# Two mixture-of-experts stages: the order and buffering of the weight split, the row loads and the activations

## The chip, the cores and the metric

One core of one Trainium2 chip runs the whole kernel as one program. The metric is the device time of an execution in microseconds; lower is better. A difference of 0.2% is about what a measurement of this kernel can tell from none.

## The reference

The input is x (4096 nodes, 128 features) and a sparse 4096 x 4096 adjacency. Four layers follow, each with a layer norm ahead and a residual add behind:

```python
x = x + gnn0(norm(x), adj)      # tanh-filtered graph product
x = x + ffn0(norm(x))           # shared expert + top 2 of 8 experts, gelu, F = 512, biases
x = x + gnn1(norm(x), adj)      # graph attention with 8 heads
x = x + ffn1(norm(x))           # top 2 of 8 experts, silu(x w1) * (x w3), H = 341, no biases
```

For each token of ffn0: softmax over 8 router logits, the two largest are kept and normalised, and `sum over the two of gate * (gelu(x W1[e] + b1[e]) W2[e] + b2[e])` is added to the shared expert's result. In ffn1 the same with `silu(x w1[e]) * (x w3[e])` ahead of w2[e]. The change touches ffn0 and ffn1 alone.

## The kernel before, in words

`sparse_ffn` is called twice from `network`: as stage 0 (ffn0, `shared` true, four hidden blocks of 128, B = 4) and as stage 1 (ffn1, three blocks of 128, 128 and 85, B = 3). Features lie on partitions, tokens along the free axis, in chunks of 512.

Each stage has a head: the router's logits, the top 2, and a slot for each of the 8192 token copies, so that the copies of an expert lie together in DRAM. POOL scatters the 4096 rows twice (L810, 2 x 32 indirect DMAs of 128 rows). Meanwhile stage 0 runs the shared expert over its 8 chunks (q = 0 to 7). Then come 23 tiles (TILES_MAX) of 512 slots, each with one expert's weights; FIRST is 8 in stage 0 and 0 in stage 1, and q = FIRST + n counts them.

The products keep fp32 accuracy by splitting each operand into a high part (rounded to fp32r) and a low part (the rest) and multiplying three times (PASSES). So every operand has two steps: a cast, and a subtraction. For tile n the five queues do this:

- SP: load_rows(n) (L611) brings the 512 slots, load_weights(n) (L601) the raw expert weights into `raw` (two buffers), and in stage 0 their biases (L604). L596 to L599 are its waits: `raw` must be free (w_low of tile n-2), and in stage 0, for the three bias slots, `y_taken` of tile n-3 must have come. load_rows stands ahead of load_weights and waits for the scatters of the tile that held the slot in the ring of six.
- POOL: take_w_high(n) (L798) casts raw to `wt[.., 0, ..]`; the scatters of results (L821, four indirect DMAs a tile) follow in the same loop: at iteration i the cast of tile i+1, then the scatters of tile i-3.
- ACT: take_x (L742) casts the turned input, gelu with bias (L776) or silu (L778) takes the up product out of PSUM to `hid`, take_high (L746) casts it, and in stage 1 take_y (L753) copies the down product.
- DVE: take_w_low (L946), take_x_low (L915), the product of stage 1 (L963), take_low (L921: hid less its high part), in stage 0 take_y (L932, which raises y_taken), and take_back (L941: the gate's product, which feeds the scatters).
- PE: expert_up(q) (L663), turn_in(q+1) (L646, transposes), expert_down(q-1) (L674), turn_back(q-2) (L685).

Every engine runs its queue in order. DVE's order within iteration q of stage 0 is y_t of q-2, take_back of q-3, w_low of q+1, hid_low of the blocks 0 to 2, xt_low of q+1, hid_low of block 3. In stage 1 it is take_back, w_low, product 0, product 1, hid_low 0, product 2, hid_low 1, xt_low, hid_low 2. PE can't start expert_up(q+1) before both w_low and xt_low of q+1. PE, ACT and DVE are each issued for tile q and meet only through semaphores; the third block of expert_up in stage 1 uses PSUM banks that the product of the first must have left.

After the last tile SP reads the scattered results back (L628), and PE and DVE add each token's two results to x. At the end of each stage POOL clears the stage's semaphores. The stage's two loads:

```python
if shared and n >= W_RING:
    sp.wait_ge(y_taken, FIRST + n - W_RING + 1)
...
for n in range(2, TILES_MAX):
    load_rows(n)
    load_weights(n)
```

## Time and profile before

| what | value |
|---|---|
| median of 3 runs | 2292.29 us (2291.56 to 2294.12) |
| profiled execution | 2289.38 us, of which the span from first to last instruction is 2287.6 us |
| PE busy | 1836.1 us (80%) |
| DVE busy | 1443.4 us (63%) |
| ACT busy | 1200.5 us (52%) |
| POOL busy | 539.1 us (24%) |
| stage 0 (ffn0): its 23 tiles | about 520 to 768 us of the span |
| stage 1 (ffn1): its 23 tiles | about 2058 to 2258 us of the span |
| mean granted TensorE clock | 0.88 of 2.4 GHz |

Times in rows are microseconds from the start of the span. The shares of the whole span say little about the two stages; what a part of them is worth is read from the timeline of a tile in the steady stretch: which engine is busy all through, or which wait ends last. Names of both stages are the same in the trace (`ffn_...`); the time tells them apart, and so does the second dimension of the weights (1024 in stage 0, 1066 in stage 1). Busy time of instructions that follow each other at once overlaps a little (a DVE instruction of 0.68 us has its successor start after 0.60).

### The profile page before, as it was taken

To read this page: it belongs to the slowest core of one execution; us is meant where nothing else is said; L and a number is where in the kernel's file an instruction comes from. 1 tells how busy PE (TensorE), PEld (TensorE's weight loads), DVE (VectorE), ACT (ScalarE), POOL (GpSimd) and SP (SyncE) were. 2 spreads that over 40 slices of the span, in tenths; PEclk is the share of its full clock that TensorE was granted. 3 is DMA by queue.
4 is the path that set the end of the run, shared out by engine and by line. 5 is a ranking of instruction groups with operands and counts; after the bars stand their busy time and mean duration, and the time that the engine had idled before them with its cause. 6 is when DMAs were issued, how large, how long until landed. Compare 5 with 4: busy or idle time off the path is not lost. (4 is left out here: it accounts for less than half of the span.)

```text
span 2287.6 us, 21844 instructions
## 1 busy us (share of the span) xinstructions
PE 1836.1 (80%) x7765; PEld 1038.6 (45%) x7765; DVE 1443.4 (63%) x1732; ACT 1200.5 (52%) x1353; POOL 539.1 (24%) x437
## 2 busy tenths in 40 slices
PE   7899996557877564299999999999999965208995
PEld 2444441435666413155555555555555521206774
DVE  2788883435555225677778977987798733207782
ACT  2344441444544014687777777777777721105551
POOL 0000000372666301100004000300130020474883
PEclk7999997787888766599999999999999986559997
DMA  2799980733333421600131013101210001824444
GB/s 110 220 306 307 301 263 5 97 77 80 107 100 101 133 77 56 219 28 26 45 100 49 31 45 100 49 31 54 82 49 31 26 23 46 96 76 116 135 133 134
DMA packets 175475, 232.32 MB, mean 102 GB/s; under 512 B 33029, under 2 KB 138757, under 8 KB 166277
## 3 DMA queue, kind: packets, MB, share of 16 engines
q1 hardware_dynamic: 165382, 210.31, 31.8%
q0 software_dynamic: 9984, 20.60, 3.1%
q8 instruction: 63, 1.03, 0.2%
q14 instruction: 46, 0.38, 0.1%
HBM read 168.72 MB, written 62.14 MB: 101 GB/s over the span
## 5 line engine op out<-in xcount | busy, mean ns | idle before, releaser
L1492 ACT ACTIVATE rows_masks<-rows_u,attn_big_gap 128x1024 fp8e4<-128x1024 f32 x640 | 681.6, 1139 | 142.1 <-PE rows_sel_ps L1372 136.2
L1372 PE MATMUL rows_sel_ps<-rows_masks,attn_vz 128*102 128x512 fp8e4 x2048 | 483.7, 382 | 30.4 <-DVE rows_masks L1551 30.4
L1372 PEld LDWEIGHTS rows_sel_ps<-rows_masks,attn_vz 128*102 128x102 bf16 x2048 | 254.5, 127 | 260.3 <-issue 77.8
L1551 DVE TENSOR_TENSOR rows_masks<-rows_masks,rows_edges 128x1024 int32<-128x1024 int32 x256 | 328.4, 1283 | 16.9 <-ACT rows_masks L1492 16.9
L1536 DVE TENSOR_SCALAR rows_masks<-rows_u,attn_gap 128x1024 fp8e4<-128x1024 f32 x384 | 296.2, 799 | 14.1 <-PE rows_sel_ps L1372 11.2
L1378 PE MATMUL rows_pair_ps<-rows_edges,attn_vz 128*102 128x512 fp8e4 x1024 | 257.6, 379 | 0.0
L821 POOL DMA_INDIRECT results<-ffn_y_rows,ffn_slot_rows x184 | 235.2, 1278 | 53.5 <-issue 50.0
L275 PE MATMUL graph_feat_ps<-graph_sim,graph_g 128*128 128x512 f32 x512 | 231.8, 596 | 5.0 <-ACT graph_sim L305 5.0
L663 PE MATMUL ffn_up_ps<-ffn_xt_high,ffn_wt 128*128 128x512 f32 (+1 forms) x460 | 183.2, 459 | 59.9 <-issue 48.9
L305 ACT ACTIVATE graph_sim<-graph_sim 128x2048 f32<-128x2048 f32 x64 | 122.4, 1913 | 157.7 <-DVE graph_sim L343 157.7
L1385 PE MATMUL rows_hole_ps<-rows_holes,attn_feats 128*128 128x512 fp8e4 x768 | 197.1, 379 | 0.0
L343 DVE SCALAR_TENSOR_TENSOR graph_sim<-graph_adj 128x2048 f32<-128x2048 f32 x64 | 146.5, 2290 | 48.2 <-PE graph_feat_ps L275 48.2
L1510 POOL TENSOR_TENSOR rows_absent<-rows_absent,rows_s 128x512 f32<-128x512 f32 x8 | 15.0, 1870 | 675.0 <-DMA rows_x<-x 675.0
L1378 PEld LDWEIGHTS rows_pair_ps<-rows_edges,attn_vz 128*102 128x102 bf16 x1024 | 130.2, 127 | 91.0
L946 DVE TENSOR_TENSOR ffn_wt<-ffn_raw,ffn_wt 128x1024 fp32r<-128x1024 f32 (+1 forms) x46 | 57.3, 1246 | 145.3 <-POOL ffn_wt L798 145.3
L810 POOL DMA_INDIRECT slots<-ffn_rows,ffn_slot_of x128 | 126.3, 987 | 91.6 <-DVE ffn_slot_of L891 53.5
L921 DVE TENSOR_TENSOR ffn_hid_low<-ffn_hid,ffn_hid_high 128x512 fp32r<-128x512 f32 (+1 forms) x193 | 128.6, 684 | 30.5 <-ACT ffn_hid_high L746 30.4
L275 PEld LDWEIGHTS graph_feat_ps<-graph_sim,graph_g 128*128 128x128 f32 x512 | 98.0, 192 | 106.9 <-issue 97.8
L663 PEld LDWEIGHTS ffn_up_ps<-ffn_xt_high,ffn_wt 128*128 128x128 f32 (+1 forms) x460 | 98.6, 214 | 100.0 <-issue 72.0
L646 PE MATMUL ffn_in_ps<-ffn_idwr,ffn_slot_rows 128*128 128x128 f32 x184 | 30.0, 290 | 120.7 <-DMA ffn_slot_rows<-slots 120.7
L776 ACT ACTIVATE ffn_hid<-ffn_up_ps,ffn_bias 128x512 f32<-128x512 f32 x92 | 63.0, 690 | 110.6 <-PE ffn_up_ps L663 109.3
L746 ACT CAST ffn_hid_high<-ffn_hid 128x512 fp32r<-128x512 f32 (+1 forms) x193 | 119.1, 618 | 0.8 <-DVE ffn_hid L963 0.8
(198 smaller groups left out, 2287.2 us busy)
## 6 DMA issues: line engine op xcount, KB each, us to landing
graph_adj<-adj SPq DMA_DIRECT2D x64, 1024.0 KB, 7.9
edge_bytes<-graph_edges SPq DMA_DIRECT2D x64, 256.0 KB, 8.3
rows_u<-u_rows SPq DMA_DIRECT2D x32, 512.0 KB, 5.1
rows_edges<-edge_bytes SPq DMA_DIRECT2D x32, 512.0 KB, 3.5
ffn_raw<-pack SPq DMA_DIRECT2D x24, 512.0 KB, 3.5
ffn_raw<-pack SPq DMA_DIRECT2D x23, 533.0 KB
ffn_slot_rows<-slots SPq DMA_DIRECT2D x46, 260.0 KB, 2.9
ffn_rows<-results SPq DMA_DIRECT2D x32, 256.0 KB, 5.2
```

The source lines that it names most:

```text
L275: last = nc.tensor.matmul(feat_ps[:, cc, :], g[:, j, :], sim[:, k % 2, u, :], start=j == 0, stop=j == TILES - 1)
L343: nc.vector.scalar_tensor_tensor(out=sim[:, k % 2, :, :], in0=adj[:, k % RING, :, :], scalar=0.0, in1=adj[:, k % RING, :, :], op0=ALU.max, ...
L663: last = nc.tensor.matmul(up_ps[0:widths[b], bank(q, b, i), :], w[:, wi, at:at + widths[b]], xt_part[m][:, q % 2, :], start=k == 0, stop=k ...
L810: nc.gpsimd.indirect_dma_start(xs_dram, bass.IndirectOffsetOnAxis(slot_of[:, k, t:t + 1], 0), rows[:, k, t, 0:SLOT_ROW], None).then_inc(sc ...
L821: nc.gpsimd.indirect_dma_start(y_dram, bass.IndirectOffsetOnAxis(slot_rows[:, n % ROWS_RING, k, P:P + 1].bitcast(mybir.dt.uint32), 0), y_r ...
L921: nc.vector.tensor_tensor(hid_part[1][at], hid[at], hid_part[0][at], ALU.subtract).then_inc(low_ready, 1)
L1372: return nc.tensor.matmul(sel_ps[0:2 * PART, 2 * i + half, :], vz[:, j, h // 2, at:at + 2 * PART], masks[:, slot, j % 2, i, half * W:(half ...
L1378: return nc.tensor.matmul(pair_ps[0:2 * PART, half, :], vz[:, j, PASS_PAIR[p], PART:3 * PART], edges[:, edge_slot(c, j), half * W:(half + ...
L1385: last = nc.tensor.matmul(hole_ps[:, :], feats[:, tile, part, :], holes[:, slot, tile % 4, :], start=tile == 0 and part == 0, stop=tile == ...
L1492: last = nc.scalar.activation(masks[:, entry % RING, j, i, :], u[:, n % 2 * 2 + i, :], ACT.Sigmoid, bias=big_gap[:, 2 * e + j, h:h + 1], s ...
L1536: last = nc.vector.tensor_scalar(masks[:, entry % RING, j, i, :], u[:, n % 2 * 2 + i, :], gap[:, 2 * e + j, h:h + 1], None, ALU.is_lt, sat ...
L1551: nc.vector.tensor_tensor(mine, mine, here.broadcast_to([P, 2, 2, CH // 4]), ALU.bitwise_and).then_inc(masks_ready, 1)
```

## The change

- `wt` has four slots instead of three; weights are cast (POOL) and split (DVE) two tiles ahead instead of one. POOL casts tile 1 too between the two halves of the L810 scatters, and tile i+2 at iteration i. DVE's take_w_low(q+2) stands at the end of iteration q, behind the last hid_low, instead of take_w_low(q+1) near its start. The raw buffers stay two.
- The biases of stage 0 have six slots (B_RING) instead of three.
- SP issues load_weights(n) ahead of load_rows(n), and the rows have eight slots instead of six (the length of `y_out`).
- `hid` has one buffer per block instead of two; gelu and silu wait for take_low of the tile before (a new wait on ACT).

```diff
--- before.py
+++ after.py
@@ -488,7 +488,8 @@
     GROUPS = -(-TILES // 3)
     FIRST = CHUNKS if shared else 0
     ITEMS = FIRST + TILES_MAX
-    ROWS_RING, W_RING, YT_RING = len(y_out), 3, 3
+    ROWS_RING, W_RING, YT_RING = len(y_out), 4, 3
+    B_RING = 6
     with Scope(nc, stage) as s:
         idwr = s.sbuf("idwr", [P, ROW])
         rows = s.sbuf("rows", [P, 2, TILES, ROW])
@@ -514,9 +515,9 @@
         raw = s.sbuf("raw", [P, 2, WCOLS])
         wt = s.sbuf("wt", [P, W_RING, 2, WCOLS], F32R)
         if shared:
-            bias = s.sbuf("bias", [P, W_RING, B + 1])
+            bias = s.sbuf("bias", [P, B_RING, B + 1])
             shared_w, shared_b = s.sbuf("shared_w", [P, 2, WCOLS], F32R), s.sbuf("shared_b", [P, B + 1])
-        hid = s.sbuf("hid", [P, 2, B, W])
+        hid = s.sbuf("hid", [P, B, W])
         hid_part = [s.sbuf(f"hid_{n}", [P, 2, B, W], F32R) for n in ("high", "low")]
         xt_part = [s.sbuf(f"xt_{n}", [P, 2, W], F32R) for n in ("high", "low")]
         y_t = s.sbuf("y_t", [P, 2, W])
@@ -530,7 +531,7 @@
             s.sem, ("rows_copied", "ids_made", "marked", "slots_ready", "table_ready", "padded"))
         slot_in = [s.sem(f"slot_in{i}") for i in range(ROWS_RING)]
         w_in = [s.sem(f"w_in{i}") for i in range(2)]
-        bias_in = [s.sem(f"bias_in{i}") for i in range(W_RING)]
+        bias_in = [s.sem(f"bias_in{i}") for i in range(B_RING)]
         w_high, w_low = s.sem("w_high"), s.sem("w_low")
         extra = 1 if shared else 0
         in_mm, x_high, x_low, up_mm, act_ready, hid_ready, high_ready, low_ready, y_mm, y_taken = map(
@@ -558,7 +559,7 @@
 
         def bias_of(q):
 
-            return shared_b[:, :] if not is_tile(q) else bias[:, (q - FIRST) % W_RING, :]
+            return shared_b[:, :] if not is_tile(q) else bias[:, (q - FIRST) % B_RING, :]
 
         def bank(q, b, i):
 
@@ -595,14 +596,14 @@
                         sp.wait_ge(w_low, extra + n - 1)
                     else:
                         sp.wait_ge(w_low, extra)
-                    if shared and n >= W_RING:
-                        sp.wait_ge(y_taken, FIRST + n - W_RING + 1)
+                    if shared and n >= B_RING:
+                        sp.wait_ge(y_taken, FIRST + n - B_RING + 1)
                     e = sp.value_load(table[0:1, TILES_MAX + n:TILES_MAX + n + 1], min_val=0, max_val=E - 1)
                     sp.dma_start(raw[:, n % 2, :], pack_dram[bass.ds(e, 1), :, :].rearrange(
                         "e p w -> p (e w)")).then_inc(w_in[n % 2], 16)
                     if shared:
-                        sp.dma_start(bias[:, n % W_RING, :], bias_dram[bass.ds(e, 1), :, :].rearrange(
-                            "e p b -> p (e b)")).then_inc(bias_in[n % W_RING], 16)
+                        sp.dma_start(bias[:, n % B_RING, :], bias_dram[bass.ds(e, 1), :, :].rearrange(
+                            "e p b -> p (e b)")).then_inc(bias_in[n % B_RING], 16)
 
                 def load_rows(n):
                     if n >= ROWS_RING:
@@ -618,8 +619,8 @@
                 for n in range(2):
                     load_rows(n)
                 for n in range(2, TILES_MAX):
+                    load_weights(n)
                     load_rows(n)
-                    load_weights(n)
                 for n in range(TILES_MAX - ROWS_RING, TILES_MAX):
                     out_done(sp, n)
                 for c in range(CHUNKS):
@@ -744,7 +745,7 @@
                 def take_high(q, b):
                     act.wait_ge(act_ready if shared else hid_ready, q * B + b + 1)
                     nc.scalar.copy(hid_part[0][0:widths[b], q % 2, b, :],
-                                   hid[0:widths[b], q % 2, b, :]).then_inc(high_ready, 1)
+                                   hid[0:widths[b], b, :]).then_inc(high_ready, 1)
 
                 def take_y(q):
                     act.wait_ge(y_mm, q + 1)
@@ -766,12 +767,14 @@
                     if q >= 2:
                         act.wait_ge(y_mm, q - 1)
                     if shared and is_tile(q):
-                        act.wait_ge(bias_in[(q - FIRST) % W_RING], ((q - FIRST) // W_RING + 1) * 16)
+                        act.wait_ge(bias_in[(q - FIRST) % B_RING], ((q - FIRST) // B_RING + 1) * 16)
                     if not shared and q >= 2:
                         take_y(q - 2)
                     for b in range(B):
                         act.wait_ge(up_mm, q * B + b + 1)
-                        to, src = hid[0:widths[b], q % 2, b, :], up_ps[0:widths[b], bank(q, b, 0), :]
+                        if q:
+                            act.wait_ge(low_ready, (q - 1) * B + b + 1)
+                        to, src = hid[0:widths[b], b, :], up_ps[0:widths[b], bank(q, b, 0), :]
                         if shared:
                             nc.scalar.activation(to, src, ACT.Gelu, bias=bias_of(q)[0:widths[b], b:b + 1]).then_inc(act_ready, 1)
                         else:
@@ -805,14 +808,15 @@
                 for k in range(2):
                     if k:
                         take_w_high(0)
+                        take_w_high(1)
                     pool.wait_ge(slots_ready, k + 1)
                     for t in range(TILES):
                         nc.gpsimd.indirect_dma_start(
                             xs_dram, bass.IndirectOffsetOnAxis(slot_of[:, k, t:t + 1], 0),
                             rows[:, k, t, 0:SLOT_ROW], None).then_inc(scattered, 16)
                 for i in range(TILES_MAX + 3):
-                    if i + 1 < TILES_MAX:
-                        take_w_high(i + 1)
+                    if i + 2 < TILES_MAX:
+                        take_w_high(i + 2)
                     n = i - 3
                     if n < 0:
                         continue
@@ -918,7 +922,7 @@
                 def take_low(q, b):
                     at = (slice(0, widths[b]), q % 2, b, slice(0, W))
                     dve.wait_ge(high_ready, q * B + b + 1)
-                    nc.vector.tensor_tensor(hid_part[1][at], hid[at], hid_part[0][at], ALU.subtract).then_inc(low_ready, 1)
+                    nc.vector.tensor_tensor(hid_part[1][at], hid[0:widths[b], b, :], hid_part[0][at], ALU.subtract).then_inc(low_ready, 1)
 
                 def take_y(q):
                     dve.wait_ge(y_mm, q + 1)
@@ -948,24 +952,25 @@
 
                 if not shared:
                     take_w_low(0)
+                    take_w_low(1)
                 take_x_low(0)
                 for q in range(ITEMS):
                     if shared and q >= 2:
                         take_y(q - 2)
                     if is_tile(q - 3):
                         take_back(q - 3)
-                    if is_tile(q + 1) and q + 1 < ITEMS:
-                        take_w_low(q + 1 - FIRST)
                     for b in range(B):
                         if not shared:
                             dve.wait_ge(act_ready, q * B + b + 1)
-                            h = hid[0:widths[b], q % 2, b, :]
+                            h = hid[0:widths[b], b, :]
                             nc.vector.tensor_tensor(h, h, up_ps[0:widths[b], bank(q, b, 1), :], ALU.mult).then_inc(hid_ready, 1)
                         if b:
                             take_low(q, b - 1)
                     if q + 1 < ITEMS:
                         take_x_low(q + 1)
                     take_low(q, B - 1)
+                    if is_tile(q + 2) and q + 2 < ITEMS:
+                        take_w_low(q + 2 - FIRST)
                 if shared:
                     take_y(ITEMS - 2)
                 take_back(ITEMS - 3)
@@ -1638,7 +1643,7 @@
 
     with Scope(nc, "pool_dma") as d:
         scattered = [d.sem(f"scattered{i}") for i in range(2)]
-        y_out = [[d.sem(f"y_out{i}_{r}") for r in range(6)] for i in range(2)]
+        y_out = [[d.sem(f"y_out{i}_{r}") for r in range(8)] for i in range(2)]
         with Scope(nc, "front") as s:
             x, xn = s.sbuf("x", [P, N]), s.sbuf("xn", [P, N])
             layer_norm(nc, "norm0", x, xn, a["row_of"], x_from=a["x_t"])
```

## Rows read from the trace of the kernel before

**Rows 1.** The page: the chain that ended last, by line

```profile
POOL results L821 3%; POOL slots L810 3%; DMA ffn_raw<-pack 1%; POOL ffn_wt L798 1%; PE ffn_up_ps L728 1%; PE ffn_up_ps L694 0%; DMA results<-ffn_y_rows,ffn_slot_rows 0%; DVE ffn_wt L946 0%; PE ffn_up_ps L663 0%; PE ffn_y_ps L674 0%; DMA ffn_rows<-results 0%; PE ffn_back_ps L701 0%; DMA ffn_slot_rows<-slots 0%; DMA slots<-ffn_rows,ffn_slot_of 0%; SPq L600 0%
```

**Rows 2.** A tile: us, busy PE, PEld, DVE, ACT, POOL, clock, DMA, GB/s

```profile
609.88:620.30 10.42, 8.42 (x33) 6.66 (x34) 5.65 (x9) 5.09 (x9) 6.55 (x6) 0.83 0.35 101
2195.85:2203.56 7.71, 7.36 (x39) 5.58 (x37) 6.24 (x10) 4.39 (x9) 6.63 (x6) 1.00 0.47 139
```

**Rows 3.** Timeline, one period of stage 0: start, us, engine, line, instruction, [idle before]

```profile
601.40 0.34 SPq L601 DMA_DIRECT2D ffn_raw<-pack  x1
...
605.08 1.04 POOL L798 CAST ffn_wt<-ffn_raw 128x1024 fp32r<-128x1024 f32 x1 [2.95 <-DMA ffn_raw<-pack]
...
606.15 1.23 DVE L946 TENSOR_TENSOR ffn_wt<-ffn_raw,ffn_wt 128x1024 fp32r<-128x1024 f32 x1 [4.95 <-POOL ffn_wt L798]
...
607.29 1.89 DVE L921 TENSOR_TENSOR ffn_hid_low<-ffn_hid,ffn_hid_high 128x512 fp32r<-128x512 f32 x3
...
609.88 0.74 PE L663 MATMUL ffn_up_ps<-ffn_xt_high,ffn_wt 128*128 128x512 f32 x1 [2.20 <-issue]
610.29 0.75 DVE L932 TENSOR_SCALAR ffn_y_t<-ffn_y_ps,ffn_bias 128x512 f32<-128x512 f32 x1
...
611.83 0.34 SPq L601 DMA_DIRECT2D ffn_raw<-pack  x1
```

**Rows 4.** Stage 1: chain, waits (us in total, times, longest), timeline

```profile
2183.73 4.54 DMA ffn_raw<-pack
...
POOL ffn_wt L798 <- DMA ffn_raw<-pack: 3.3, 6, 1.1
...
2197.25 1.27 DVE L946 TENSOR_TENSOR ffn_wt<-ffn_raw,ffn_wt 128x1066 fp32r<-128x1066 f32 x1 [0.37 <-POOL ffn_wt L798]
```

**Rows 5.** Timeline of PE, tiles 1 and 2 of stage 0

```profile
530.97 0.39 PE L663 MATMUL ffn_up_ps<-ffn_xt_high,ffn_wt 128*128 128x512 f32 x1
...
537.38 0.48 PE L663 MATMUL ffn_up_ps<-ffn_xt_high,ffn_wt 128*128 128x512 f32 x1 [0.21 <-issue]
...
543.50 0.60 PE L685 MATMUL ffn_back_ps<-ffn_idwr,ffn_y_t 128*128 128x128 f32 x4
```

**Rows 6.** Timeline of POOL's scatters in the period of rows 3

```profile
606.27 1.96 POOL L821 DMA_INDIRECT results<-ffn_y_rows,ffn_slot_rows  x1 [0.16 <-issue]
...
608.53 1.49 POOL L821 DMA_INDIRECT results<-ffn_y_rows,ffn_slot_rows  x1 [0.30 <-issue]
...
610.32 0.97 POOL L821 DMA_INDIRECT results<-ffn_y_rows,ffn_slot_rows  x1 [0.30 <-issue]
```

**Rows 7.** Timeline, heads of both stages: DVE and POOL side by side

```profile
473.38 0.72 DVE L921 TENSOR_TENSOR ffn_hid_low<-ffn_hid,ffn_hid_high 128x512 fp32r<-128x512 f32 x1 [1.74 <-ACT ffn_hid_high L746]
...
2011.87 1.27 DVE L946 TENSOR_TENSOR ffn_wt<-ffn_raw,ffn_wt 128x1066 fp32r<-128x1066 f32 x1 [37.57 <-POOL ffn_wt L798]
2012.01 1.98 POOL L810 DMA_INDIRECT slots<-ffn_rows,ffn_slot_of  x1 [0.17 <-issue]
```

**Rows 8.** Timeline, stage 0: first results, last up, last scatter, clearing

```profile
548.77 0.68 DVE L941 TENSOR_TENSOR ffn_y_rows<-ffn_back_ps,ffn_slot_rows 128x512 f32<-128x512 f32 x1
...
554.32 1.96 POOL L821 DMA_INDIRECT results<-ffn_y_rows,ffn_slot_rows  x1 [0.16 <-issue]
...
744.37 0.47 PE L663 MATMUL ffn_up_ps<-ffn_xt_high,ffn_wt 128*128 128x512 f32 x1 [1.06 <-issue]
...
767.16 0.96 POOL L821 DMA_INDIRECT results<-ffn_y_rows,ffn_slot_rows  x1 [0.30 <-issue]
...
794.97 0.17 DVE L159 MEMSET norm_mean_of<- 128x128 f32 x1 [4.55 <-PEq L69]
```

**Rows 9.** Timeline, a tile of stage 1: silu, product, third block of up

```profile
2197.53 0.60 ACT L778 ACTIVATE ffn_hid<-ffn_up_ps 128x512 f32<-128x512 f32 x1 [1.21 <-PE ffn_up_ps L663]
...
2198.43 0.68 DVE L963 TENSOR_TENSOR ffn_hid<-ffn_hid,ffn_up_ps 128x512 f32<-128x512 f32 x1
...
2199.26 0.43 PE L663 MATMUL ffn_up_ps<-ffn_xt_high,ffn_wt 128*85 128x512 f32 x1 [0.35 <-DVE ffn_hid L963]
```

## The prediction, as it stood before the result was known

> **What bounds the kernel now.** The chain of work that ended last [rows 1] has POOL at its head: the indirect scatters of L821 and L810, then the transfer of raw weights and the POOL cast of L798. The change touches only the two expert stages, so I read those next, as stretches [rows 2]. Stage 0 (ffn0, 23 tiles) has a period of 10.42 us in which no engine is full: PE 8.42 at a granted clock of 0.83, POOL 6.55, DVE 5.65, ACT 5.09. Stage 1 (ffn1) has 7.71 us with PE 7.36 and POOL 6.63, clock 1.00. So stage 0 waits on a latency, and stage 1 is nearly full.
>
> The latency is in the timeline of one period [rows 3]. The raw weights are issued at 601.40, POOL casts them at 605.08, DVE takes the low half at 606.15, and behind that 1.23 us stand three hid_low, xt_low, one more hid_low and y_t (610.29, 0.75 us). The next weight load is issued at 611.83, 0.79 us after y_t ends. That is the wait on y_taken in load_weights, which guards the three bias slots. PE starts the next tile at 609.88 after 2.20 us of idling, because x_low stands behind w_low on DVE. The cycle is 3.68 (transfer) + 1.07 + 4.14 (DVE queue) + 0.75 + 0.79 = 10.43 us, the whole period. Nothing else is needed to explain it.
>
> **The change part by part.**
>
> *Six bias slots.* load_weights(n) now asks for y_taken three tiles earlier, long past. The closed cycle above is gone. What is late next is worked out below.
>
> *Weights two tiles ahead, ring of four.* The POOL cast at iteration i is now tile i+2, and waits for the down product of tile i-2, the same product as before; so POOL's own order keeps its timing. w_low(q+2) moves to the end of DVE's iteration. Its cast is done by then, and PE needs it a tile later. The raw buffers stay two: load(n) waits for w_low(n-2), now at the end of iteration n-4, and the cast of n stands at the start of iteration n-2. In stage 0, at the 6.5 us a tile worked out below, x_low ends at 6.4, a hid_low 0.6 later and w_low 1.2 later: 8.2, plus 0.6 to the issue and 3.7 of transfer [rows 3] gives 12.5; the cast is due at 13.0 or later. In stage 1 the last hid_low ended at 2196.2 (w_low's start at 2197.25 less 0.37 of idling and a take_back of 0.7 [rows 4]), so w_low ends at 2197.4; 0.6 and a transfer of 4.54 [rows 4] give 2202.5, and the next cast is due 7.7 after 2195.9: 2203.6. Hidden in both, by about 1 us while POOL is on time, by more as it lags.
>
> *What PE would do alone.* Two tiles of stage 0 ran with weights at hand [rows 5]: up starts at 530.97 and 537.38, 6.41 us apart at full clock and without a turn_back; with one, from 537.38 to 543.50 plus at most 0.6, PE needs 6.5 us a tile. ACT (5.09) and DVE (5.65) fit in that. The next x_low ended 0.1 us before PE wanted it, and w_low no longer stands ahead of it.
>
> *What POOL does.* Its tile is cast 1.04 + 0.16, and four scatters of 0.97 with 0.30 between them [rows 3, 6]: 5.98 us. But in all 19 tiles of the steady stretch the scatter behind the cast takes 1.96 and the next 1.49 [rows 6]. The first starts inside w_low, the second inside a hid_low. Likewise a scatter of L810 begun 0.14 us into w_low took 1.98 [rows 7]: POOL waits for the DVE instruction to end. Both inputs of w_low and hid_low lie in SBUF. These DVE instructions remain (1.2 + 4 x 0.6 us a tile), so POOL pays: bounds are 0 and all of them, 3.6; the rows of before say 0.99 + 0.52 = 1.5. With two tiles in hand POOL falls behind PE until PE waits for casts, and w_low then again follows its cast at once, as in the rows; so I take 1.5. POOL's tile is 7.5, more than PE's 6.5: POOL is the new bound of stage 0.
>
> The Trainium skill ("SBUF — State Buffer", Who interferes with whom) says that the shared port pair is an exclusive lock, and that an instruction with two SBUF inputs contends with GpSimd's reads. The trace agrees with the lock. The page infers that tensor_tensor does not stall descriptor generation; by that POOL would need 5.98 and PE would bound the stage. The 1.98 us scatter speaks against it.
>
> *Sum for stage 0.* Tile 3's up starts at 537.4 + 6.5 + 1.5 (the 1.5 is below) = 545.4 in place of 547.7. Its take_back(0), now behind w_low, ends some 3.1 us later; in before it started at 548.77 [rows 8] and POOL took it up only at 554.3. So POOL starts the scatters at 548.5. From there 17 tiles with a cast, 17 x 7.5 = 127.5, and six sets of four scatters alone, 6 x 4 x 1.27 = 30.5, with 0.5 for contention: 707.0. Before, the last one ended at 768.1 [rows 8]. Gain 61.1 us. If PE bound it: last up at 545.4 + 19 x 6.5 = 668.9, and the 23.8 us from there to the end [rows 8] give 692.7, gain 75.
>
> *Cast of tile 1 moved into the scatters of L810.* Before, it ran behind them, free. POOL's scatters are on the path (PE idles for them), so it costs 1.04 to 1.08, and up to 1.0 more where it meets hid_low or w_low: I take 1.5 in stage 0 (in the sum) and 1.3 in stage 1, bounds 1.0 and 2.3 each.
>
> *w_low out of the head of stage 1's iterations.* Now w_low(q+1) starts at 2197.25 [rows 4], and the product of hid waits for it until 2198.43 although its silu ended at 2198.13; PE's third block starts at 2199.26 after 0.35 us of idling [rows 9]. With w_low behind the last hid_low, DVE is free at 2198.1 or earlier; the product starts some 0.26 earlier and the period becomes 7.45. That is 19 x 0.26 = 4.9 us. Six casts waited for their transfer, 3.3 us in all [rows 4]; of this I count 2. take_back is now behind w_low: once, until POOL's lag covers it, 0.8. POOL's tile in stage 1 is 5.98 + 1.7 (busy 6.63 [rows 2] against 4.9 for a cast and four scatters alone), but its cast no longer pushes DVE, and w_low then meets the cast in place of a scatter: about 7.4. Net: 4.9 + 2 - 1.3 - 0.8 = 4.8 us, bounds -12 (the third rival) and +9.
>
> *Rows ring of eight.* load_rows(n) waits for the scatters of n-8, and stands behind load_weights(n), as late as iteration n-3's start. With POOL lagging by six microseconds these scatters landed before. Nothing.
>
> *One buffer for hid.* ACT's gelu or silu of block b waits for hid_low of the tile before. The last one ends 0.5 us after the next tile's start, and its gelu is due 4.4 us after. Nothing; if DVE came to lag by 4 us it would be paid one for one.
>
> *Ten more semaphores* (five a stage) to clear: 4.55 us of clearing [rows 8] for some fifty gives 0.1 each at most: 0.7 lost.
>
> Sum: 61.1 + 4.8 - 0.7 = 65.2 us off the profiled execution's 2289.4, 2224.2. The median of the runs is 2.9 higher, 2292.3: forecast 2227.1.
>
> **The rivals.**
> *PE bounds stage 0* (POOL free of the DVE instructions, or meeting them less as they move): gain 75 and 5, 2212. For it: the clash depends on phase, and 0.96 us scatters exist beside busy DVE. Against it: 1.96 and 1.49 in all tiles.
> *More contention.* DVE's chain of hid_low and w_low is denser; 1 us more on POOL's tile, 8.5, costs 17: 2244.
> *Cast and w_low take turns in stage 1.* The cast begins as the last hid_low ends and w_low follows 0.05 us later; if the cast goes first and DVE waits 1.0, the third block starts 0.54 later each tile, period 8.25. A hid_low begun inside a cast took 0.72 instead of 0.69 [rows 7], so DVE may wait too. That is 10.3 lost in place of 4.8 gained net: 2243. Against it: after one such tile POOL lags by over 0.5, and w_low goes first.
> The skill's page says that the second to issue fully blocks, which is this rival's mechanism; the 0.72 row neither shows nor excludes it.
> *Slower than before.* POOL and DVE in one chain: a take_back stands behind a w_low that waits for a cast queued behind four scatters. If each tile then paid cast 1.04, w_low 1.22, y 0.65, back 0.65, scatters 5.08 and 1.5 in a row, the period would be 10.3 in stage 0 and about 8.4 in stage 1: no gain there, 12 lost here, 2304. It decides once POOL's lag reaches a full tile; but take_back(n) is behind the w_low of an earlier cast, and four scatters (5.1 us) stand in POOL's queue meanwhile. I give it 3%.
> *It doesn't do what it says:* two raw buffers, so no second tile in hand. A buffer's cycle is 0.6 + 3.7 + 1.04 + 1.2 = 6.5 us for two tiles; not limiting. 2%, 2290.
>
> **How the numbers follow.** Forecast (POOL bound near 7.5, stage 1 a little faster) 55%; PE bound 20%; more contention 12%; turns in stage 1 8%; chain 3%; no effect 2%. The range from 2211 (PE bound, stage 1 at +7) to 2246 (one more microsecond of contention, or turns) leaves out some 15 to 20%. A measurement here tells 0.2% from no change: faster 0.95, same 0.02, slower 0.03.
>
> **What would show it.** Right: no long wait of L798 for its transfer in stage 0; weight issues no longer 0.8 behind y_t; tile spacing near 6.5 at first and near 7.5 later; POOL back to back, a scatter near 2.0 in each tile. PE bound: spacing 6.5 throughout and idle time on POOL. Wrong: spacing above 9, w_low waiting for casts with POOL idle, or mult of stage 1 behind w_low again.

## The result, and the profile of the changed kernel

| | before | after |
|---|---|---|
| median (4 runs each) | 2293.19 us (2291.56 to 2294.12) | 2216.82 us (2211.8 to 2216.88) |
| ratio | | 0.9659, 95% interval 0.9644 to 0.9673 |
| profiled execution | 2289.38, span 2287.6 | 2216.81, span 2215.0 |
| stage 0, first up of a tile to last scatter | 522.23 to 768.12 | 526.76 to 700.11 |
| stage 1, the same | 2060.74 to 2257.64 | 1995.39 to 2184.79 |

The forecast was 2227.1 with a range of 2211 to 2246, and 65.2 us of gain. The spans differ by 72.6. I split them at the four times of the table. Stage 0 ends 68.0 earlier (768.12 less 700.11). The stretch between the stages is 2.7 longer (1295.3 against 1292.6). Stage 1 is 7.5 shorter (189.4 against 196.9), and what follows it 0.28 longer. 68.01 - 2.66 + 7.50 - 0.28 = 72.57.

The page of after, its engines and the chain that ended last by line, against [rows 1]:

```profile
PE 1808.7 (82%) x7765; PEld 1017.9 (46%) x7765; DVE 1462.1 (66%) x1732; ACT 1197.0 (54%) x1353; POOL 523.7 (24%) x437
...
PE ffn_up_ps L664 5%; POOL slots L814 3%; PE ffn_y_ps L675 2%; PE ffn_up_ps L729 1%; PE ffn_in_ps L647 0%; POOL results L825 0%; PE ffn_up_ps L695 0%; PE ffn_back_ps L686 0%; DMA ffn_rows<-results 0%; PE ffn_back_ps L702 0%; DMA ffn_slot_rows<-slots 0%; DMA slots<-ffn_rows,ffn_slot_of 0%; DMA results<-ffn_y_rows,ffn_slot_rows 0%; POOL ffn_wt L801 0%; DMA ffn_region_c<-region 0%
```

The transfer of raw weights, 1% of the chain before, is gone from its head, the scatters of results fell from 3% to 0%, and the up product leads. One period of each stage, the same view and columns as [rows 2] (us, busy PE, PEld, DVE, ACT, POOL, clock, DMA share, GB/s):

```profile
598.92:605.71 6.79, 6.72 (x34) 5.34 (x33) 6.38 (x8) 4.98 (x11) 5.71 (x6) 1.00 0.54 165
2087.07:2094.53 7.46, 7.34 (x38) 5.57 (x36) 6.25 (x10) 4.40 (x9) 6.38 (x6) 1.00 0.49 144
```

Stage 0's tile went from 10.42 to 6.79 us, stage 1's from 7.71 to 7.46. The granted clock of stage 0's tile rose from 0.83 to 1.00, the 2.4 GHz level; before, PE idled 2.20 us ahead of each tile's up product, now PE is busy 6.72 of 6.79 us. The steps of up from tile to tile in stage 0 are 8.09, 6.52, 6.51, 6.51, 6.66, then sixteen of 6.80, and 6.51 once the casts have ended; in stage 1 they are 9.72, 7.36, then 7.45.

Two kinds of wait of stage 0 in after (530 to 700 us; total, times, longest):

```profile
POOL ffn_wt L801 <- DMA ffn_raw<-pack: 8.5, 2, 5.2
...
PEld ffn_up_ps L664 <- issue: 6.2, 19, 0.8
```

POOL's cast waits for its transfer twice, at the start; the longest is ahead of the cast at 548.01, when POOL has no scatters yet. Before, it waited 2.95 us in the period of [rows 3]. The period itself, all engines in one timeline (start, us, engine, instruction, idle before), of which POOL's lines stand complete:

```profile
598.92 1.05 POOL L801 CAST ffn_wt<-ffn_raw 128x1024 fp32r<-128x1024 f32 x1
599.06 2.07 DVE L925 TENSOR_TENSOR ffn_hid_low<-ffn_hid,ffn_hid_high 128x512 fp32r<-128x512 f32 x2 [0.39 <-ACT ffn_hid_high L747]
600.13 1.25 POOL L825 DMA_INDIRECT results<-ffn_y_rows,ffn_slot_rows  x1 [0.17 <-issue]
...
601.05 0.68 DVE L919 TENSOR_TENSOR ffn_xt_low<-ffn_in_ps,ffn_xt_high 128x512 fp32r<-128x512 f32 x1
601.65 0.67 DVE L925 TENSOR_TENSOR ffn_hid_low<-ffn_hid,ffn_hid_high 128x512 fp32r<-128x512 f32 x1
601.69 1.48 POOL L825 DMA_INDIRECT results<-ffn_y_rows,ffn_slot_rows  x1 [0.30 <-issue]
...
601.83 0.47 PE L664 MATMUL ffn_up_ps<-ffn_xt_high,ffn_wt 128*128 128x512 f32 x1
602.25 1.21 DVE L950 TENSOR_TENSOR ffn_wt<-ffn_raw,ffn_wt 128x1024 fp32r<-128x1024 f32 x1
603.39 0.74 DVE L936 TENSOR_SCALAR ffn_y_t<-ffn_y_ps,ffn_bias 128x512 f32<-128x512 f32 x1
603.47 0.97 POOL L825 DMA_INDIRECT results<-ffn_y_rows,ffn_slot_rows  x1 [0.30 <-issue]
...
604.22 0.34 SPq L602 DMA_DIRECT2D ffn_raw<-pack  x1
...
604.75 0.97 POOL L825 DMA_INDIRECT results<-ffn_y_rows,ffn_slot_rows  x1 [0.30 <-issue]
...
605.71 1.06 POOL L801 CAST ffn_wt<-ffn_raw 128x1024 fp32r<-128x1024 f32 x1
605.84 1.48 DVE L925 TENSOR_TENSOR ffn_hid_low<-ffn_hid,ffn_hid_high 128x512 fp32r<-128x512 f32 x1 [0.38 <-ACT ffn_hid_high L747]
```

POOL runs one instruction after another from 598.92 to 605.71: 1.05 + 0.17 + 1.25 + 0.30 + 1.48 + 0.30 + 0.97 + 0.30 + 0.97 = 6.79. It is the bound, as forecast, but it pays 0.28 + 0.51 = 0.8 for meeting DVE and not 1.5. w_low (602.25 to 603.46) begins inside a scatter begun before it and ends just as the next begins (603.47), so no scatter starts inside it. The other half of the meeting is new: a hid_low that starts 0.13 or 0.14 us into a cast ends 0.8 late (two take 2.07 and one 1.48, where one alone takes 0.68 and a second behind it adds 0.6). xt_low and so PE's next up (601.83) stand behind it. That is how POOL's period reaches PE: not by a late weight.

### The profile page after: what moved, and what is told of

The parts are those of the page before. It is cut to its first block and busy times, and to the rows that moved or that the text cites. A ratio compares the mean times of both kernels' runs of the same rounds, so it can differ in the third digit from the quotient of the medians.

```text
span 2215.0 us, 22031 instructions
## 1 busy us (share of the span) xinstructions
PE 1808.7 (82%) x7765; PEld 1017.9 (46%) x7765; DVE 1462.1 (66%) x1732; ACT 1197.0 (54%) x1353; POOL 523.7 (24%) x437
## 5 line engine op out<-in xcount | busy, mean ns | idle before, releaser
L825 POOL DMA_INDIRECT results<-ffn_y_rows,ffn_slot_rows x184 | 194.5, 1057 | 58.5 <-issue 47.8
L664 PE MATMUL ffn_up_ps<-ffn_xt_high,ffn_wt 128*128 128x512 f32 (+1 forms) x460 | 163.2, 412 | 9.5 <-issue 4.3
L925 DVE TENSOR_TENSOR ffn_hid_low<-ffn_hid,ffn_hid_high 128x512 fp32r<-128x512 f32 (+1 forms) x193 | 145.4, 762 | 37.9 <-ACT ffn_hid_high L747 37.3
L647 PE MATMUL ffn_in_ps<-ffn_idwr,ffn_slot_rows 128*128 128x128 f32 x184 | 28.5, 279 | 124.0 <-DMA ffn_slot_rows<-slots 124.0
L1390 PEld LDWEIGHTS rows_hole_ps<-rows_holes,attn_feats 128*128 128x128 bf16 x768 | 75.2, 98 | 85.0
L675 PE MATMUL ffn_y_ps<-ffn_hid_high,ffn_wt 128*128 128x512 f32 x322 | 112.3, 407 | 0.0
```

The costliest lines, as they stand in the source:

```text
L664: last = nc.tensor.matmul(up_ps[0:widths[b], bank(q, b, i), :], w[:, wi, at:at + widths[b]], xt_part[m][:, q % 2, :], start=k == 0, stop=k ...
L675: last = nc.tensor.matmul(y_ps[:, q % 2, :], w[0:widths[b], wi, UPW + b * P:UPW + (b + 1) * P], hid_part[m][0:widths[b], q % 2, b, :], sta ...
L825: nc.gpsimd.indirect_dma_start(y_dram, bass.IndirectOffsetOnAxis(slot_rows[:, n % ROWS_RING, k, P:P + 1].bitcast(mybir.dt.uint32), 0), y_r ...
L1390: last = nc.tensor.matmul(hole_ps[:, :], feats[:, tile, part, :], holes[:, slot, tile % 4, :], start=tile == 0 and part == 0, stop=tile == ...
```

## The experiments

In each the steps of up, the times of POOL's instructions and the median are given. Every ratio is against the kernel before, run on the same chip beside it. "The period" is that of the steady tiles of stage 0 unless stage 1 is named.

**1. The bias slots alone, in the kernel before** (`bias_only`):

```diff
     ROWS_RING, W_RING, YT_RING = len(y_out), 3, 3
+    B_RING = 6
...
-                    if shared and n >= W_RING:
-                        sp.wait_ge(y_taken, FIRST + n - W_RING + 1)
+                    if shared and n >= B_RING:
+                        sp.wait_ge(y_taken, FIRST + n - B_RING + 1)
```

The other uses of the ring's length for the biases are changed with it.

> The kernel before with six bias slots and nothing else: weights one tile ahead, ring of three, w_low near the start of DVE's iteration, hid in two buffers, rows ahead of weights. Theory (the bias wait alone closed the 10.4 us cycle of stage 0; POOL bounds what is left): weight issues no longer behind y_t, tile period of stage 0 between 6.8 and 7.5 us, stage 1 as before at 7.7; about 2293 - 57 = 2236 us, 2225 at best. Rival (the gain needs the second tile of lead): stage 0 stays near 10 us a tile, 2285 to 2293 us.

Measured: 2240.03 (2232.94 to 2242.29), 0.9765 (0.9741 to 0.9789). The total is as expected, the period is not (6.8 to 7.5 was): stage 0 ends at 716.1 and its steady steps are uneven, 7.49 to 8.95. Stage 1 is uneven too, 7.71 to 9.29. Waits of 560 to 690:

```profile
DVE ffn_wt L947 <- POOL ffn_wt L799: 39.9, 17, 3.5
...
POOL ffn_wt L799 <- DMA ffn_raw<-pack: 6.5, 9, 1.5
```

A slot for a few bytes held the whole stage: three more of them give 52.0 of the 68.0 us by which stage 0 ends earlier (768.1 to 716.1). In what remains w_low waits for POOL, 2.3 us in each of 17 tiles.

**2. The changed kernel with four bias slots** (`bias_four`: `B_RING = 4`):

> The changed kernel with four bias slots in place of six: the load of tile n then waits for y_t of tile n-4, which stands at the start of DVE's iteration n-2, while w_low of tile n stands at the end of that same iteration. Theory (the bias wait makes a cycle through DVE's y_t, the load, the cast and w_low): 0.8 + 3.7 + 1.05 + 0.1 + 1.2 + 0.75 = 7.6 us a tile in stage 0 in place of 6.80, +15 us, about 2232 us; stage 1 unchanged at 7.45. Rival (with the second tile of lead the bias wait is hidden): 6.80 and 2217 us.

Measured: 2229.73 (2228.12 to 2236.24), 0.973 (0.9715 to 0.9745). About half of the steady steps are 7.52 or 7.53, the others 7.02 to 8.04 and one 9.52. The timeline shows a cycle that is closed again:

```profile
595.63 0.34 SPq L602 DMA_DIRECT2D ffn_raw<-pack  x1
...
599.39 1.05 POOL L801 CAST ffn_wt<-ffn_raw 128x1024 fp32r<-128x1024 f32 x1
...
600.48 1.23 DVE L950 TENSOR_TENSOR ffn_wt<-ffn_raw,ffn_wt 128x1024 fp32r<-128x1024 f32 x1 [2.01 <-POOL ffn_wt L801]
601.62 0.75 DVE L936 TENSOR_SCALAR ffn_y_t<-ffn_y_ps,ffn_bias 128x512 f32<-128x512 f32 x1
...
603.16 0.34 SPq L602 DMA_DIRECT2D ffn_raw<-pack  x1
```

3.76 to the cast, 1.09 to w_low, 1.14 to y_t, 0.75 for it and 0.79 to the next issue make 7.53, the period. It is the chain of [rows 3] less the five DVE instructions that stood between w_low and y_t there. Four slots are to weights two tiles ahead what three were to weights one tile ahead.

**3. w_low back near the start of DVE's iteration** (`low_early`), all else as after:

```diff
                         take_back(q - 3)
+                    if is_tile(q + 2) and q + 2 < ITEMS:
+                        take_w_low(q + 2 - FIRST)
                     for b in range(B):
...
                     take_low(q, B - 1)
-                    if is_tile(q + 2) and q + 2 < ITEMS:
-                        take_w_low(q + 2 - FIRST)
```

> The changed kernel with take_w_low(q+2) moved back ahead of the block loop of DVE's iteration; still two tiles ahead, ring of four. Theory (stage 1 gained because the product of hid no longer stands behind w_low): stage 1 goes back from 7.45 to about 7.7 us a tile, +5 us; in stage 0 w_low follows its cast and takes the scatter behind it, period 6.8 to 7.5, +0 to +13; together 2222 to 2235 us. Rival (the lead alone did it, the place in the queue is nothing): 2217 us, stage 1 at 7.45.

Measured: 2227.48 (2226.81 to 2227.98), 0.9714 (0.9698 to 0.973). The period is 7.50 and stage 0 ends at 708.31; stage 1's is 7.72, as before the change. This is the period that I forecast for after, with the clashes of [rows 6]:

```profile
599.08 1.04 POOL L801 CAST ffn_wt<-ffn_raw 128x1024 fp32r<-128x1024 f32 x1
600.16 1.23 DVE L950 TENSOR_TENSOR ffn_wt<-ffn_raw,ffn_wt 128x1024 fp32r<-128x1024 f32 x1 [2.01 <-POOL ffn_wt L801]
600.29 1.95 POOL L825 DMA_INDIRECT results<-ffn_y_rows,ffn_slot_rows  x1 [0.17 <-issue]
...
602.55 1.49 POOL L825 DMA_INDIRECT results<-ffn_y_rows,ffn_slot_rows  x1 [0.30 <-issue]
...
606.57 1.06 POOL L801 CAST ffn_wt<-ffn_raw 128x1024 fp32r<-128x1024 f32 x1
```

w_low waits 2.01 us for the cast, runs at once behind it, and the scatter behind the cast is caught in it (1.95 in place of 0.97), the next in a hid_low (1.49). From 599.08 to 606.57 is 7.49. With w_low at the end of the iteration w_low never waits for the cast, so that meeting doesn't take place. The place of w_low is worth 0.70 us a tile in stage 0 and 0.27 in stage 1.

**4. Bias slots and a rows ring of eight, in the kernel before** (`bias_rows`: experiment 1 and `for r in range(8)` in y_out):

> The kernel before with six bias slots and eight rows slots; weights still one tile ahead, w_low near the start of DVE's iteration, rows ahead of weights. With the bias slots alone stage 0 took 7.50 to 8.95 us a tile. Theory (the unevenness is the rows ring, and 7.50 is POOL's own tile with w_low on top of the scatter behind its cast): an even 7.50 us a tile in stage 0, 7.7 and less unevenness in stage 1, about 2229 us. Rival (the unevenness comes from weights that are only one tile ahead): tiles stay uneven, 2238 us.

Measured: 2226.56 (2225.55 to 2232.73), 0.9715 (0.9695 to 0.9734), the period an even 7.51, stage 0's end at 710.07, stage 1's period 7.72. These are the periods and, within the intervals, the total of `low_early`, with three weight slots, one tile of lead and the old order on SP. So a second tile of lead brings no gain in the total by itself. That it is what lets w_low go last is argued and not shown: no run has w_low last with one tile of lead.

**5. The rows ring of six, in the changed kernel** (`rows_six`: `for r in range(6)`):

> The changed kernel with the rows ring of six in place of eight, nothing else. The run with hid in two buffers and six rows came at 2229 us, with uneven tiles of 6.5 to 8.4 us in stage 0 and PE waiting for its rows. Theory now (the ring did it: POOL lags, so load_rows of tile n waits for scatters that are late and holds the weights behind it): about 2229 us again, stage 0 uneven, stage 1 at 7.45. Rival (the two buffers of hid did it): 2217 us, 6.80 a tile.

Measured: 2226.93 (2224.71 to 2229.7), 0.9714 (0.9698 to 0.973), beside 2214.98 for after on the same chip (experiment 11). The steps are uneven, 6.5 to 8.6 and one of 10.06. Waits, 560 to 690:

```profile
PEld ffn_in_ps L647 <- DMA ffn_slot_rows<-slots: 17.2, 14, 2.3
...
PE ffn_in_ps L647 <- DMA ffn_slot_rows<-slots: 11.7, 11, 1.9
POOL ffn_wt L801 <- DMA ffn_raw<-pack: 9.6, 10, 1.5
```

PE's loading of the rows (PEld L647) waits 14 times; in after no such wait is in the list of 530 to 700. SP's queue stands at load_rows(n) until POOL has scattered tile n-6, and the weights of tile n+1 are behind it: so POOL, which is late, waits for a transfer that its own lateness has held back. Two more slots are worth 12 us.

**6. Two buffers for hid again** (`hid_two`), and the rows ring of six to make room for them:

```diff
-        hid = s.sbuf("hid", [P, B, W])
+        hid = s.sbuf("hid", [P, 2, B, W])
...
-                        if q:
-                            act.wait_ge(low_ready, (q - 1) * B + b + 1)
...
-        y_out = [[d.sem(f"y_out{i}_{r}") for r in range(8)] for i in range(2)]
+        y_out = [[d.sem(f"y_out{i}_{r}") for r in range(6)] for i in range(2)]
```

> The changed kernel with two parts undone together, since one makes room for the other in SBUF: hid in two buffers again (without the new wait on ACT), and a rows ring of six in place of eight. Theory (neither part costs or gains time, both only fit the memory): tile periods 6.80 and 7.45, 2217 us within 3. Rival (the ring of eight carries part of the gain, since POOL lags by several us): stage 0 above 7 us a tile, 2221 us or more.

Measured: 2229.0 (2225.32 to 2230.62), 0.9726 (0.9711 to 0.974), not the 2217 or so that I expected: I had taken the rows ring for free. Against `rows_six` (0.9714), which has one hid buffer and the same ring, the intervals overlap: the second buffer gives nothing that these runs can tell, and the miss is the ring's, which `rows_six` was made to show. Two hid buffers with a ring of eight were not run.

**7. POOL's casts moved to ACT** (`act_cast`), behind the last take_high of ACT's iteration, for tiles from 2 on:

```diff
+                def take_w_high(n):
+                    if n >= W_RING:
+                        act.wait_ge(y_mm, FIRST + n - W_RING + 1)
+                    act.wait_ge(w_in[n % 2], (n // 2 + 1) * 16)
+                    nc.scalar.copy(wt[:, n % W_RING, 0, :], raw[:, n % 2, :]).then_inc(w_cast, 1)
...
                     take_high(q, B - 1)
+                    if is_tile(q) and q + 2 < ITEMS:
+                        take_w_high(q + 2 - FIRST)
...
-                    if i + 2 < TILES_MAX:
-                        take_w_high(i + 2)
```

DVE's w_low waits for ACT's count of casts for these tiles.

> The changed kernel with the casts of tiles 2 to 22 on ACT, at the end of its iteration behind the last take_high, in place of POOL; tiles 0 and 1 stay on POOL. Theory (POOL, back to back at 6.80 us a tile, bounds stage 0): POOL falls to about 5.1 plus clashes, PE bounds at 6.5 us a tile; 17 x 0.29 = 5 us less and a shorter tail, about 2210 us; ACT goes from 5.0 to 6.0 us a tile and fits. Stage 1 stays at 7.45. Rival (PE and DVE themselves bound at 6.80, POOL only happens to be full): 2217 us, or more if ACT's added 1 us delays gelu.

Measured: 2208.1 (2204.54 to 2210.22), 0.9628 (0.9611 to 0.9645). All steps but the first (7.75) are 6.50 to 6.52 and stage 0 ends at 692.22; stage 1's period stays at 7.45. Steady stretch (columns of [rows 2]), cast and w_low, and POOL's waits of 560 to 680:

```profile
600.00:678.00 78.00, 78.00 (x383) 63.83 (x382) 65.83 (x95) 67.56 (x116) 58.38 (x50) 1.00 0.46 134
```

```profile
603.70 1.08 ACT L760 CAST ffn_wt<-ffn_raw 128x1024 fp32r<-128x1024 f32 x1
...
604.81 1.23 DVE L959 TENSOR_TENSOR ffn_wt<-ffn_raw,ffn_wt 128x1024 fp32r<-128x1024 f32 x1
...
605.07 1.81 POOL L831 DMA_INDIRECT results<-ffn_y_rows,ffn_slot_rows  x1 [0.30 <-issue]
```

```profile
POOL results L831 <- DVE ffn_y_rows L951: 12.8, 19, 0.7
```

PE is busy all 78 us and POOL now waits for DVE once a tile: PE is the bound. A scatter begun inside w_low still takes 1.81, and costs nothing, since POOL has the time. The hid_low of both kernels, 520 to 700 us (total busy, mean ns of one, idle before), after first:

```profile
L925 DVE TENSOR_TENSOR ffn_hid_low<-ffn_hid,ffn_hid_high 128x512 fp32r<-128x512 f32 x93 | 76.2, 835 | 14.8 <-ACT ffn_hid_high L747 14.3
```

```profile
L931 DVE TENSOR_TENSOR ffn_hid_low<-ffn_hid,ffn_hid_high 128x512 fp32r<-128x512 f32 x93 | 63.8, 687 | 22.0 <-ACT ffn_hid_high L747 22.0
```

With the casts off POOL, the 93 hid_low lose 12.4 us: it was the cast that blocked them.

**8. The same with a rows ring of six** (`act_cast_six`):

> The casts of tiles 2 to 22 on ACT, with the rows ring of six. Theory (the ring of eight only covers POOL's lag; a POOL that keeps up with PE needs six): 6.50 and 7.45 us a tile, 2208 us as with eight. Rival (rows are late in themselves, whatever POOL does): 2215 us or more, PE waiting for rows.

Measured: 2209.17 (2208.85 to 2212.17), 0.9637 (0.9621 to 0.9652), steps 6.50 but for a few up to 7.96. With POOL relieved the two slots that were worth 12 us are worth 1 or nothing. So the ring of eight pays almost wholly for POOL's lag. A little is left: PEld waits for rows 7 times here (4.1 us, 560 to 690), and in the profiled execution stage 0 takes 2.5 us longer from its first up to its last scatter (169.8 against 167.3).

**9. A second cast on POOL** (`cast_twice`), into a spare buffer; it is work that nothing needs:

```diff
+                    if n:
+                        pool.wait_ge(spare_made, n)
+                    nc.gpsimd.tensor_copy(spare_w[:, :], raw[:, n % 2, :]).then_inc(spare_made, 1)
                     nc.gpsimd.tensor_copy(wt[:, n % W_RING, 0, :], raw[:, n % 2, :]).then_inc(w_high, 1)
```

> The changed kernel with a second cast of the same raw weights into a scratch tensor ahead of each cast on POOL (46 more casts of 1.05 us, all for nothing). Theory (POOL bounds stage 0, has room in stage 1): stage 0's period rises from 6.80 to about 7.85 us, +18 us, each head +1 to 2 for two more casts, stage 1 at 7.45 to 7.6; 2237 to 2242 us. Rival (stage 0 bound by PE and DVE, POOL with slack): only the heads, 2219 to 2222 us.

Measured: 2247.34 (2245.18 to 2248.53), 0.9801 (0.9785 to 0.9818). The period of stage 0 is 7.77, 0.97 more for a cast of 1.0: POOL's own work goes straight into the period. Stage 1 is the miss: 8.33, where 7.45 to 7.6 was expected and with it a total of 2237 to 2242. Its timeline:

```profile
2089.30 2.14 DVE L930 TENSOR_TENSOR ffn_hid_low<-ffn_hid,ffn_hid_high 128x512 fp32r<-128x512 f32 x1
2089.80 1.09 POOL L806 CAST ffn_wt<-ffn_raw 128x1066 fp32r<-128x1066 f32 x1
...
2093.86 2.00 POOL L830 DMA_INDIRECT results<-ffn_y_rows,ffn_slot_rows  x1 [0.30 <-issue]
...
2097.11 1.09 POOL L805 CAST ffn_spare_w<-ffn_raw 128x1066 fp32r<-128x1066 f32 x1
2097.70 2.07 DVE L930 TENSOR_TENSOR ffn_hid_low<-ffn_hid,ffn_hid_high 128x512 fp32r<-128x512 f32 x1
2098.13 1.08 POOL L806 CAST ffn_wt<-ffn_raw 128x1066 fp32r<-128x1066 f32 x1
```

One hid_low is held through the rest of one cast and all of the next (2.14, 2.07), and a scatter is caught in w_low again (2.00). POOL has no idle time between 2088.78 and 2097.11, the starts of two spare casts. I had counted its tile at 5.98 + 1.05 + little, and left out 1.3 of clashes: the same kind of error as in the prediction, with the other sign.

Experiments 7 and 9 each change two things: POOL's work, and how long a hid_low is held. In stage 0 of this run it is held through both casts:

```profile
606.41 2.44 DVE L930 TENSOR_TENSOR ffn_hid_low<-ffn_hid,ffn_hid_high 128x512 fp32r<-128x512 f32 x1 [0.39 <-ACT ffn_hid_high L749]
```

That is 0.97 more than in after, as much as the period grew. So the two runs alone don't separate a full POOL from a held DVE. That POOL sets the pace is read from the timeline of after: in every steady tile POOL has no idle time but the 0.17 and 0.30 between its instructions, and the held hid_low ends 0.55 us after the cast, so its end follows POOL and not ACT.

**10. The cast of tile 1 back behind the scatters of L810** (`head_back`), and the same with the casts on ACT (`act_cast_head`):

```diff
                         take_w_high(0)
-                        take_w_high(1)
...
+                take_w_high(1)
                 for i in range(TILES_MAX + 3):
```

> The changed kernel with the cast of tile 1 moved back behind the 64 scatters of L810, everything else as changed. Theory (the second cast stands on the path between the scatters): the 64 scatters take 83.9 us in stage 0 and 82.7 in stage 1, as before, in place of 86.2 and 83.6; 3.1 us less, about 2214 us. Rival (the second tile's early cast starts its pipeline earlier and pays for itself): the first tiles lose what the head wins, 2217 us.

> The casts of tiles 2 to 22 on ACT (2208.1 us) and the cast of tile 1 behind the 64 scatters of L810. Theory: the two gains add, 2208 - 3.1 = 2205 us. Rival (the head's gain is lost in the first tiles): 2208 us.

Measured: 2211.28 (2209.02 to 2214.78), 0.9654 (0.9641 to 0.9668), and 2206.95 (2203.81 to 2208.14), 0.963 (0.9617 to 0.9643). The 64 scatters with their casts take 84.88 us in stage 0 and 82.92 in stage 1, against 86.16 and 83.55 in after and 83.88 and 82.69 before. So 1.3 and 0.64 come back, 2 us in all and not the whole 3.1. The 1.0 of stage 0 that stays isn't the second cast's: the 64 issues alone add up to 63.8 us in before, 64.8 in `head_back` and 65.1 in after, so the scatters meet DVE more in the changed kernel wherever that cast stands. Why is not shown. The ratios can't tell 2 us from none, nor do they decide between the two forecasts of `act_cast_head` (2205 and 2208). In after the pair of casts in the head and its next two scatters are:

```profile
474.57 2.02 POOL L801 CAST ffn_wt<-ffn_raw 128x1024 fp32r<-128x1024 f32 x2
476.76 1.24 POOL L814 DMA_INDIRECT slots<-ffn_rows,ffn_slot_of  x1 [0.17 <-issue]
478.31 1.48 POOL L814 DMA_INDIRECT slots<-ffn_rows,ffn_slot_of  x1 [0.30 <-issue]
```

**11. The changed kernel again** (`after_again`), on the chip of experiments 4, 5 and 8, with no edit:

> The changed kernel itself, beside the others on one chip: 2217 us by its own runs, periods 6.80 and 7.45; no theory differs here. It gives the spread that differences of a few us among these kernels are to be held against.

Measured: 2214.98 (2212.0 to 2217.15), 0.9654 (0.9639 to 0.9668), period 6.81 and 7.45. It is the base for `rows_six` above.

Both versions with the casts on ACT have a lower median than the changed kernel and than the one before: 2208.1 and 2206.95, 0.963 of before.

## Why the prediction held, point by point

- **The closed cycle of 10.43 us and its opening.** Right. `bias_only` alone ends stage 0 52 us earlier, and four slots close the cycle again at 7.53, by the same terms less the five DVE instructions.
- **PE alone 6.5.** Right: 6.51 to 6.52 in the first tiles of after, and everywhere in `act_cast`. The rival "PE bounds stage 0" had the last scatter at 692.7; with the casts off POOL it is at 692.22. It failed for after because POOL needs 6.79, clashes included, 0.3 more than PE.
- **POOL's tile 7.5.** The bound was right, its size was the mis-sized term: 6.79. The step that failed is "until PE waits for casts, and w_low then again follows its cast at once". PE doesn't wait for casts: hid_low is held by them, and x_low and up are late with it, so w_low never has to wait and stays out of the scatters' starts. `low_early` and `bias_rows` have the 7.5, and in both w_low does follow its cast at once. POOL doesn't fall ever further behind either: in every steady tile of after the first scatter starts 2.2 us after its product is ready, 5.0 in before. From the first scatter's start to the last one's end is 148.2 us in after and was forecast as 158.5, so 10.3 us too long: 17 x 0.7 = 11.9 too much for the tiles with a cast, some 1.7 too little for the six sets of scatters without one.
- **The start of stage 0.** The first scatter was to come at 548.5 and came at 551.89, 3.4 late. The head grew by 2.3 (86.16 less 83.88; I took 1.5 for the cast, and 2.3 was the upper bound; by `head_back` 1.3 of it is the cast's), and the head itself began 2.1 later (its first scatter at 432.88 against 430.81), which lies ahead of the change; why is open (it was at 431.35 in `head_back`). 10.3 - 3.4 leaves the 6.9 by which stage 0 ends before the 707.0 of the forecast.
- **Stage 1.** A period of 7.45 was forecast and measured. From its first up to the end I forecast 6.1 us of gain (4.9 + 2 - 0.8) and 7.5 came. `low_early` keeps 7.72, so the gain is from the place of w_low, as argued. The head grew by 0.9, not 1.3.
- **"Cast and w_low take turns".** The meeting took place, both ways round. Twice at the start of stage 0 w_low waited (2.06 in place of 1.22), as this rival has it:

```profile
548.01 1.27 POOL L801 CAST ffn_wt<-ffn_raw 128x1024 fp32r<-128x1024 f32 x1 [5.24 <-DMA ffn_raw<-pack]
548.29 2.06 DVE L950 TENSOR_TENSOR ffn_wt<-ffn_raw,ffn_wt 128x1024 fp32r<-128x1024 f32 x1
```

  In stage 1, for which the rival was meant, it is the cast that waits, in all 19 tiles from 2012 on:

```profile
2086.76 0.68 DVE L925 TENSOR_TENSOR ffn_hid_low<-ffn_hid,ffn_hid_high 85x512 fp32r<-85x512 f32 x1
2087.07 2.49 POOL L801 CAST ffn_wt<-ffn_raw 128x1066 fp32r<-128x1066 f32 x1
2087.35 1.26 DVE L950 TENSOR_TENSOR ffn_wt<-ffn_raw,ffn_wt 128x1066 fp32r<-128x1066 f32 x1
```

  The cast, alone 1.04 to 1.09, begins inside the last hid_low and 0.28 us ahead of w_low, takes 2.49 and ends 0.95 after w_low: it has waited for both, with no cost to DVE, which was the side on PE's path. At 548.01 the cast stands at the same offsets to a hid_low and to w_low (0.31 and 0.28) and goes first. So these offsets don't decide which one wins; what does is not shown. (The hid_low ahead of it has 85 partitions in stage 1 and 128 in stage 0, and the weights are wider in stage 1.) POOL runs without a break in stage 1 too, with the 2.49 in its 7.45; but the period is 7.45 in `act_cast` as well, with the casts off POOL, so the stretched cast costs nothing.
- **Rows ring "nothing".** Wrong as the value of that edit, though right for the time of after: the eight slots are not waited for, but six would have cost 12 us. I looked for whether eight is enough and took the row loads of before as unchanged; with the stage at 6.8 in place of 10.4, six are not enough: in the steady tiles of `rows_six` the scatters start 4 to 6 us behind their product, where they are 2.2 behind with eight. With the ring at six my sum would have been the same 2227.1, and `rows_six` gives 2226.93: two errors, 10 us too much for POOL's clashes and 12 too little for the ring, that would have cancelled by luck.
- **One hid buffer "nothing".** Right: gelu never waits for it in the waits of after, and a second buffer gives nothing.
- **Semaphores 0.7.** The wait for the clearing of stage 0 is 4.91 in after against 4.55 [rows 8], 0.36 more; what follows stage 1 is 0.28 longer, which makes 0.64 for both:

```profile
728.16 0.17 DVE L159 MEMSET norm_mean_of<- 128x128 f32 x1 [4.91 <-PEq L69]
```

- **Between the stages** 2.7 us were lost. The head explains 0.9 and the clearing 0.36. The other 1.4 is within what this stretch varies by (1290.8 in `bias_only`, 1296.8 in `act_cast`) and stays unexplained.
- **The median's distance.** The profiled execution of before lies 3.8 under the median of its four runs, that of after on its own. So the medians differ by 76.4 where the spans differ by 72.6. Of the 7.4 by which the spans' gain is above the 65.2 forecast, 6.9 are stage 0's and the rest is stage 1 with what lies between and behind.
- **Two sums of the rivals** are slightly off: the terms of "slower than before" add up to 10.14 and not 10.3, and 10.3 lost in place of 4.8 gained gives 2242.2 and not 2243. Neither moves the forecast.

In short, stage 0's tile went down in three steps, each shown by a run: 10.4 with three bias slots, 7.5 to 8.95 with six, 7.5 with a rows ring of eight, 6.8 with w_low last. A fourth, the casts on ACT, is not in the change: 6.5, PE's own.

## What to carry to other kernels

When a period is longer than any engine's work in it, add up the chain from one load's issue to the next, and look for the smallest buffer whose release closes it. When a stage becomes faster, ask again of every ring how many tiles the slowest consumer is behind, the rings that were enough before included. Where two engines get in each other's way, the price hangs on which instruction starts inside which, so a price read from one order of work is no price for another: bound it from both sides, and see whether the engine that pays is the one with time to spare.

## What the runs showed of the hardware

- An indirect DMA's issue on POOL takes 0.97 us; begun inside a DVE subtraction with both inputs in SBUF, it takes longer by about what that one still has to run: 1.95 to 1.98 in w_low, 1.48 in a hid_low. Begun 0.36 us into a hid_low it takes 1.16, and 0.32 us into xt_low, which has one input in PSUM, 0.96 (601.05 and 597.27 in `act_cast`). The DVE instruction isn't slowed (w_low 1.21 to 1.23 in both cases), and one that begins inside a scatter's issue pays nothing (602.25 in after).
- A POOL cast holds a hid_low that begins 0.13 us inside it to its end: 1.48 in place of 0.68, and 2.07 to 2.44 where a second cast follows at once; DVE doesn't get in between. The 0.72 of [rows 7] could show little of this: that hid_low began only 0.16 us before the cast's end.
- A cast that begins inside a hid_low waits for it (1.30 at 2195.91 in before, 1.04 to 1.09 alone). Where w_low follows that hid_low at once, either outcome was seen: the cast first (548.01 in after, w_low 2.06) or w_low first (2087.07, cast 2.49). A scatter in the same place waits for the hid_low alone (601.69, 1.48).
- So of a cast and a subtraction either can be the one that waits, and of a scatter and a subtraction only the scatter. By the Trainium skill ("SBUF — State Buffer", Who interferes with whom) the shared pair is an exclusive lock and the order of issue decides who blocks: the casts agree with the lock, with the numbers above, and with the order in the steady tiles of stage 0, but by the profile's start times not at 2087.07, where the cast starts first and w_low goes first. It infers that tensor_tensor doesn't hold up descriptor generation: the 1.95 us scatters of `low_early` disagree, and POOL's tile would be 5.98 by it where 6.79 was measured.
- The same cast takes 1.04 us on POOL and 1.08 on ACT, and on ACT no hid_low was held by it (687 ns on average against 835).
